# Moving work of the last chain and of the first batch in a fused MoE, retention and attention kernel

**Profiler page.** The page is one execution under the profiler, slowest core; times in us unless marked ns, Lnnn a source line. Parts: engine busy times, 40 slices in busy tenths (PEclk is TensorE's granted clock), DMA queues, the critical chain, the costliest instruction groups (busy, mean ns, idle before and its releaser), DMA issues.

```text
span 610.7 us, 11041 instructions
## 1 busy us (share of the span) xinstructions
PE 559.8 (92%) x3866; PEld 496.7 (81%) x3866; DVE 487.6 (80%) x906; ACT 284.7 (47%) x527; POOL 269.6 (44%) x237
## 2 busy tenths in 40 slices
PE   8987999999999999999999998989769788999993
PEld 8887989989998998999899888979645666666762
DVE  3698977788898878879887888888666999877475
ACT  6674546536554653654455354536212025533441
POOL 2754214042323605253462527263682756859122
PEclk9999999999999999999999999999996899988998
DMA  8910000100100110110012011102570000000001
GB/s 305 341 53 2 1 2 19 43 1 26 52 0 0 34 60 0 43 69 0 0 52 77 0 52 43 43 0 60 183 283 1 0 2 0 1 0 2 1 19 52
DMA packets 17433, 29.29 MB, mean 48 GB/s; under 512 B 1394, under 2 KB 11898, under 8 KB 17410
## 3 DMA queue, kind: packets, MB, share of 16 engines
q1 hardware_dynamic: 17410, 29.00, 13.5%
HBM read 23.36 MB, written 5.64 MB: 47 GB/s over the span
## 4 chain that ended last, share of the span: by engine, by line
PE 55%; DVE 26%; issue 10%; POOL 5%; ACT 2%; DMA 1%; DVEq 1%; SPq 0%; ACTq 0%; POOLq 0%
PE pu L304 4%; PE pu L306 4%; PE pu L305 4%; DVE state L1016 4%; PE pg L304 4%; DVE h_lo L974 4%; POOL state L508 4%; PE acc L304 4%; PE pg L306 4%; PE pg L305 4%; PE acc L305 3%; PE acc L306 3%; PE r L1711 2%; DVE kv L1024 2%; DVE ring_dve L384 2%
## 5 line engine op out<-in xcount | busy, mean ns | idle before, releaser
L989 DVE SCALAR_TENSOR_TENSOR hidden<-hidden,coef,pu 128x512 f32<-128x512 f32 x144 | 106.1, 740 | 58.2 <-PE pu L306 31.4
L796 ACT ACTIVATE hidden<-pg 128x512 f32<-128x512 f32 x144 | 85.2, 597 | 113.1 <-PE pg L306 104.3
L974 DVE TENSOR_TENSOR h_lo<-hidden,h_hi 128x512 fp32r<-128x512 f32 x136 | 126.3, 930 | 0.9
L508 POOL TENSOR_TENSOR state<-state,qT 128x512 f32<-128x512 f32 x31 | 43.2, 1393 | 140.8 <-DVE state L1016 140.8
L729 ACT ACTIVATE h_hi<-hidden 128x512 fp32r<-128x512 f32 x122 | 76.5, 627 | 43.2 <-DVE hidden L989 43.2
L304 PE MATMUL acc<-h_hi,w_hi 128*128 128x256 f32 x272 | 80.2, 295 | 7.3 <-DVE h_lo L974 7.2
L304 PE MATMUL pg<-x_hi,w_hi 128*128 (+1 forms) x270 | 81.2, 301 | 0.0
L304 PE MATMUL pu<-x_hi,w_hi 128*128 (+1 forms) x270 | 77.9, 288 | 0.5 <-DVE hidden L989 0.5
L305 PE MATMUL acc<-h_lo,w_hi 128*128 128x256 f32 x272 | 76.9, 283 | 0.0
L306 PE MATMUL acc<-h_hi,w_lo 128*128 128x256 f32 x272 | 76.8, 283 | 0.0
L305 PE MATMUL pu<-x_lo,w_hi 128*128 (+1 forms) x270 | 76.3, 283 | 0.0
(11 more groups left out here) (249 smaller groups left out, 1290.1 us busy)
## 6 DMA issues: line engine op xcount, KB each, us to landing
qkvp_scratch<-stage SPq DMA_DIRECT2D x7, 512.0 KB, 2.6
att<-qkvp_scratch SPq DMA_DIRECT2D x2, 1792.0 KB, 11.8
w_raw_third<-experts SPq DMA_DIRECT2D x2, 768.0 KB, 6.5
w_raw_fourth<-experts SPq DMA_DIRECT2D x2, 768.0 KB, 6.6
w_raw<-experts SPq DMA_DIRECT2D x2, 768.0 KB, 6.6
kq<-qkvp_scratch SPq DMA_DIRECT2D x2, 768.0 KB, 5.0
kq<-qkvp_scratch SPq DMA_DIRECT2D x2, 640.0 KB, 4.2
x_sb<-xT SPq DMA_DIRECT2D x9, 128.0 KB, 2.6
```

The costliest lines, as they stand in the source:

```text
L508: nc.gpsimd.tensor_tensor(s, s, qT[:, :].unsqueeze(1).broadcast_to((P, 2, T)), ALU.mult).then_inc(qs_done, 1)
L796: nc.scalar.activation(hidden[:, s:s + 2 * T], pg[n % 2][:, :], ACT.Silu).then_inc(silu_done, 1)
L974: vec.tensor_tensor(h_lo[:, s:s + 2 * T], hidden[:, s:s + 2 * T], h_hi[:, s:s + 2 * T].bitcast(F32), ALU.subtract).then_inc(lo_done, 1)
L989: vec.scalar_tensor_tensor(out=hidden[:, s:s + 2 * T], in0=hidden[:, s:s + 2 * T], scalar=coef[:, bass.ds(b * NE + n // 2, 1)], in1=pu[n % ...
```

**Timings so far.**

| stretch of the trace, us | what it is | TensorE busy | VectorE busy | ScalarE busy | GpSimd busy | granted clock |
|---|---|---|---|---|---|---|
| 0 to 31.25 | batch 0, to unit 10 | 27.94 | 14.77 | 20.65 | 16.38 | 1.00 |
| 31.25 to 53.80 | batch 0, to unit 17 | 16.66 | 22.17 | 13.88 | 14.37 | 1.00 |
| 53.80 to 431.00 | the seven loop batches | 367.47 | 316.79 | 193.06 | 140.33 | 1.00 |
| 431.00 to 471.20 | last chain, alone | 30.26 | 23.68 | 7.76 | 22.40 | 0.87 |
| 471.20 to 610.70 | last stage | 117.43 | 110.20 | 49.37 | 76.09 | 0.92 |

**Computes.**

```python
x = x + attn_ref(cond_ref(x, probs, shared), ...)      # x: 8 x 256 x 128
x = x + ffn_ref(cond2_ref(x, W1, b1, v, prompt_type), ...)

def cond_ref(h, gating, sg, Wg, Wu, Wd, Sg, Su, Sd):   # 8 experts and a shared one, F = 512
    outs = silu(h @ Wg[e]) * (h @ Wu[e]) @ Wd[e]       # weighted sum over e
def attn_ref(x, Wq, Wk, Wv, Wg, bg, Wo, bo, gamma, beta):
    G = swish(x @ Wg + bg)
    ret = ((Q @ K.T / scale) * decay_mask) @ V          # 16 heads of 8: linear attention with decay
    return (layernorm(ret) * gamma + beta) * G @ Wo + bo
def cond2_ref(hidden, W1, b1, v, type):                # masked softmax pooling, divided by a count
    s = tanh(hidden @ W1 + b1) @ v
    return softmax(where(mask[type], s, -inf)) @ hidden / cnt
def ffn_ref(x, ...):                                   # attention over the 8 batches, layernorm,
    ...                                                # router, one of 8 gelu experts, layernorm
```

**Patch.**

- `PLAIN` goes from 8 to 10: two more units of batch 0 take the plain down product.
- The set-up operations of units 13 to 17 of batch 0 go to units 7 to 11.
- In every chain TensorE makes k and v first, and their four products with the high part before it waits for the low part; k and v have a semaphore of their own. The pooling product goes ahead of the turn of `x2T`.
- In the last chain alone: the outer products are written to the PSUM buffers `pg`, which the scans read; the product of gamma and the centred values is made by VectorE from PSUM, in place of a copy on ScalarE and a product on GpSimd; ScalarE makes the diagonal; the low part of `w1` is made by GpSimd ahead of its last early scores; fillers are added before the last down products and the projections, and two fillers are taken away ahead of the turn of the exponentials.

```diff
-PLAIN = 8
+PLAIN = 10
...
-        cond_hi, cond_lo, kvqg_ready = sem("cond_hi"), sem("cond_lo"), sem("kvqg_ready")
+        cond_hi, cond_lo, kv_ready, qg_ready = sem("cond_hi"), sem("cond_lo"), sem("kv_ready"), sem("qg_ready")
...
+            pool.wait_ge(w1_hi_done, 1)
+            nc.gpsimd.tensor_tensor(w1_lo[:, :], w1_raw[:, :], w1_hi[:, :].bitcast(F32), ALU.subtract).then_inc(w1_lo_done, 1)
-            scale_norm(LAST)
...
-            pool.wait_ge(w1_hi_done, 1)
-            nc.gpsimd.tensor_tensor(w1_lo[:, :], w1_raw[:, :], w1_hi[:, :].bitcast(F32), ALU.subtract).then_inc(w1_lo_done, 1)
...
                 if n == 3:
-                    act.wait_ge(kvqg_ready, b)
+                    act.wait_ge(kv_ready, b)
                 if n == 4:
+                    act.wait_ge(qg_ready, b)
...
                 if n == 8:
-                    nc.scalar.activation(cenT[:, :], r1[:, 0:T], ACT.Copy).then_inc(cen_done, 1)
+                    if not last:
+                        nc.scalar.activation(cenT[:, :], r1[:, 0:T], ACT.Copy).then_inc(cen_done, 1)
+                if n == 9 and last:
+                    g = nw[:, 3 * JT:4 * JT]
+                    act.wait_ge(rstd_step, pb * (RSTEPS + JT) + RSTEPS)
+                    for j in range(JT):
+                        nc.scalar.activation(diag[:, j * P:(j + 1) * P], ident[:, :], ACT.Copy,
+                                             scale=g[:, j:j + 1]).then_inc(rstd_step, 1)
                 if n == 10 and last:
...
             def setup(n):
-                if n == 13:
+                if n == 7:
-                if n == 14:
+                if n == 8:
-                if n in (15, 16):
-                    j = n - 15
+                if n in (9, 10):
+                    j = n - 9
...
-                if n == 17:
+                if n == 11:
                 if n == 6:
...
-            def scan(m):
-                s = (m % 2) * 2 * T
+            def kv_slot(m, last):
+                return pg[m % 2][:, :] if last else kv[:, m % 2 * 2 * T:(m % 2 + 1) * 2 * T]
+            def scan(m, last):
-                                       kv[:, s:s + 512], 0.0, ALU.mult, ALU.add).then_inc(state_done, 1)
-            def outer(pb, m):
+                                       kv_slot(m, last), 0.0, ALU.mult, ALU.add).then_inc(state_done, 1)
+            def outer(pb, m, last):
-                s = (m % 2) * 2 * T
-                vec.tensor_tensor(kv[:, s:s + 512].rearrange("p (a t) -> p a t", a=2),
+                vec.tensor_tensor(kv_slot(m, last).rearrange("p (a t) -> p a t", a=2),
...
-            def rstd_end(pb):
+            def rstd_end(pb, last):
-                for j in range(JT):
-                    vec.tensor_scalar(diag[:, j * P:(j + 1) * P], ident[:, :], g[:, j:j + 1], None,
-                                      ALU.mult).then_inc(rstd_step, 1)
+                if not last:
+                    for j in range(JT):
+                        vec.tensor_scalar(diag[:, j * P:(j + 1) * P], ident[:, :], g[:, j:j + 1], None,
+                                          ALU.mult).then_inc(rstd_step, 1)
             def store_qkv(b, pb, j, last):
...
                 if n == 4:
-                    outer(pb, 0)
-                    outer(pb, 1)
+                    outer(pb, 0, last)
+                    outer(pb, 1, last)
-                    scan(0)
+                    scan(0, last)
                 if n == 5:
-                    outer(pb, 2)
+                    outer(pb, 2, last)
-                    scan(1)
+                    scan(1, last)
                 if n == 6:
-                    outer(pb, 3)
+                    outer(pb, 3, last)
-                    scan(2)
+                    scan(2, last)
                 if n == 7:
-                    scan(3)
+                    scan(3, last)
...
+                        if n == 9 and last:
+                            dve.wait_ge(sq_done, b)
+                            dve.wait_ge(gammaT_done, b)
+                            vec.tensor_tensor(gammaT[:, :], gammaT[:, :], r1[:, 0:T], ALU.mult).then_inc(scaled_done, 1)
                         if n == 9:
                         if n == 15:
...
                         if n == 12:
                     if n == 9 and not first:
-                        rstd_end(b - 1)
+                        rstd_end(b - 1, last)
...
         def _(pe):
-            def keep_busy(n):
+            def keep_busy(n, into=pu[1]):
-                    mmul(pu[1][:, :], p_hi[:, 0:P], p_hi[:, :], start=True, stop=True)
+                    mmul(into[:, :], p_hi[:, 0:P], p_hi[:, :], start=True, stop=True)
             def fill(pb, n):
...
             def chain(n, b, pb, middle=False):
                 if n == 2:
+                    fill(pb, 2)
+                    pe.wait_ge(cond_hi, b)
+                    kv_of = ((WK, r0[:, 0:T]), (WV, r0[:, T:2 * T]))
+                    for k, (at, dst) in enumerate(kv_of):
+                        mmul(dst, p_hi[:, at:at + P], c_hi[:, :], start=(k == 0), stop=False)
+                        mmul(dst, p_lo[:, at:at + P], c_hi[:, :], start=False, stop=False)
-                    for i, dst in ((WK // P, r0[:, 0:T]), (WV // P, r0[:, T:2 * T]), (WQ // P, r1[:, 0:T]),
-                                   (WGATE // P, r1[:, T:2 * T])):
+                    for k, (at, dst) in enumerate(kv_of):
+                        last = mmul(dst, p_hi[:, at:at + P], c_lo[:, :], start=False, stop=(k == 1))
+                    last.then_inc(kv_ready, 1)
+                    for i, dst in ((WQ // P, r1[:, 0:T]), (WGATE // P, r1[:, T:2 * T])):
-                    last.then_inc(kvqg_ready, 1)
+                    last.then_inc(qg_ready, 1)
                 if n == 3:
...
                 if n == 12 and not middle:
+                    mmul(r2[0:A, 0:T], projw[:, WPOOL:WPOOL + A], x2T[:, :], start=True, stop=True).then_inc(pre_ready, 1)
-                    mmul(r2[0:A, 0:T], projw[:, WPOOL:WPOOL + A], x2T[:, :], start=True, stop=True).then_inc(pre_ready, 1)
                 if n == 13:
                 if n == 15:
-                    fill(pb, 5)
+                    fill(pb, 3)
...
                     if n == UNITS - 1 and not first and not last:
+                    if last and n == 0:
+                        pe.wait_ge(h_done, B * UNITS - 1)
+                        keep_busy(5, pu[0])
```

**Forecast.** TensorE paced batch 0 up to unit 9, then VectorE was nearly full; the last chain's steps count in full. Batch 0 4.5, chain 6.1 and loop 1.5 us sum to 12.1 us less: 603.6 us, range 598.5 to 609.

**After the run.** The edit saved 1.5% of the run time.

The changed kernel took 604.89 us, the median of 4 runs (604.37 to 605.61), against 614.06 us (612.36 to 616.46) for the kernel before: a ratio of 0.9849, 95% interval 0.9805 to 0.9892, or 9.2 us less. The profiled span fell from 610.7 to 603.2 us, 7.5 us; that is less than 9.2 us because the profiled execution of the kernel before, 612.51 us, was one of its shorter ones.

A forecast was written before the change was run, and what follows sets the result against it.

The forecast's parts named there:

- both places of the gain: Batch 0 and the last chain: TensorE has idle time in both; 4.5 us and 6.1 us less were forecast.
- VectorE's load in batch 0: Units 8 to 17: nine steps at 2.3 us save 6.4 us; set-up operations overrun at units 7 to 10, leaving 4.5 us.
- k and v first: Last chain: the copy of v no longer waits for all twelve projection products and starts about 1.1 us earlier.
- In the loop the same edit: Loop: TensorE is busy 367 of 377 us, so earlier k and v can give little: 1.5 us.
- The outer products in PSUM: Last chain: scans slowed beside GpSimd get part back with input in PSUM; with GpSimd's own slow product, 1.3 us.
- The gamma product: Last chain: on GpSimd behind its scores it ended at 457.79, the broadcast product at 456.14; moving it gives 1.6 us.
- The copy dropped: Last chain: the copy dropped from ScalarE and the diagonal moved there together give 0.5 us.
- A clock that falls less: Last chain: a clock that falls less gives 0.5 us.
- The step that failed: Last chain: the pooling product first and two fillers fewer give 1.1 us.
- its way to end slower: Set-up operations at units 7 to 10 delay hidden values; GpSimd's earlier `w1` product delays scores and softmax: 619 us, slower chance 0.02.
- The last stage: After the last chain: it follows the chain and only shifts, with no gain of its own.

**Why the prediction was right, and where one of its steps missed.**

The forecast was a faster kernel at 603.6 us (598.5 to 609), by 12.1 us from a base of 615.7. The kernel took 604.89 us, 9.2 us less than 614.06 (1.5%). The direction and both places of the gain were right. That the time came within 1.3 us is in part luck: the gain was 2.9 us smaller than forecast while the base, with a fourth run, was 1.6 us lower, and inside the sum a chain that gained more than forecast made up for steps that gained less or lost.

**The main cause: VectorE's load in batch 0.** In the kernel before, the small set-up operations stood at units 13 to 17, where VectorE also makes the low part of every unit; TensorE waited 5.9 us for low parts. With both moves of the change it waited 1.2 us, and unit 2 of batch 1 came 4.80 us earlier. With batch 0 put back and the rest of the change kept, the kernel was 0.7% faster than before (ratio 0.993, 0.9895 to 0.9966) where the full change was 1.5% faster, so about half of the result is batch 0's. The prediction gave it 4.5 us: 6.4 us for nine steps at 2.3 us each, less what the set-up operations would overrun. Both parts are in the trace. Units 8 to 17 took 20.8 us, 6.4 us less than before, and units 2 to 8, where the first set-up operations now stand, took 14.92 instead of 13.80 us, 1.1 us more; another 0.4 us went between unit 17 and unit 2 of batch 1.

**The two moves in batch 0 need each other.** The prediction priced them as one, and did not say what each would do alone. With the ten plain groups alone, unit 17 came 40.88 us after unit 2 against 40.93 us before, a gain of nothing: VectorE had idle time at those units already, and the set-up operations at units 13 to 16 still stopped TensorE for 5.8 us. With the set-up operations moved alone, the steps from unit 9 to 11 took 4.1 and 4.6 us instead of 2.3 and 2.5 us, since low parts were still made there; unit 17 came 0.7 us earlier, and batch 1 started no earlier (47.20 us against 47.24 us). The plain groups make room where the set-up operations go. How much of the 4.80 us takes both moves is less sure: in the trace with the set-up operations moved alone TensorE ran at half its clock for 3.33 us, which cost it about 1.7 us (estimated from that row), and each half was traced once.

**k and v first: right.** The forecast was 1.1 us; the stretch from the last low part to the first outer product went from 5.71 to 4.55 us, 1.16 us. In the loop the same edit was given 1.5 us, and that term was too large: the loop's stretch shrank by 0.36 us, where TensorE was busy for 367 of 377 us and so had little idle time to win. No run puts this edit back alone.

**The outer products in PSUM: right, but sized too small.** The forecast was 1.3 us. With them put back into SBUF the stretch from the first outer product to the square of the centred values grew from 9.57 to 11.62 us: 2.05 us. The second scan went from 1.21 to 1.87 us, and GpSimd's third product from 1.29 to 2.09 us.

**The gamma product: right.** The forecast was 1.6 us and the wait that went away was 1.65 us. That its place in GpSimd's order was the cause, and not GpSimd's speed, is shown by the product put back on GpSimd ahead of its scores: the gated norm started 0.27 us later than in the changed kernel, the time of the extra copy. The copy dropped (0.28 us) and the diagonal on ScalarE (0.57 us) gave 0.85 us against the 0.5 us forecast. A clock that falls less was given 0.5 us; as far as `x2T`, the chain's output behind the output projection, that came: the projection ran at full clock and the stretch from the gated norm to `x2T` shrank by 0.52 us. Behind `x2T` the clock did the opposite.

**The step that failed: the stretch behind `x2T`.** The prediction gave 1.1 us for the pooling product ahead of the turn of `x2T` and for two fillers fewer. The stretch from `x2T` to the last batch's first q, k, v grew by 2.59 us instead. Up to the turn of the exponentials nothing was lost: the masks ahead of them started 4.67 us behind `x2T` against 4.21 us before, held up by VectorE's first early product, but with two fillers fewer the turn of the exponentials began 6.27 us behind `x2T`, against 6.33 us before. The loss lies behind that turn. The copy of its result stands in VectorE's order behind the second early product, and started 1.19 us later than before; and from that copy to q, k, v the work took 1.40 us more, with TensorE at half its clock, behind a wait of 2.97 us: its first product there took 2.08 us instead of 1.16 us. The cause is GpSimd's `w1` product, put ahead of its scores: GpSimd idled 8.34 us until `w1` had been loaded and copied, and then did its scores while VectorE did its own, whose two products grew from 1.72 and 0.95 us to 2.66 and 2.35 us. With only that order undone, the second product was 0.95 us and the stretch 11.34 us, so 2.3 of the 2.6 us came back: 1.58 us by the earlier copy, 0.72 us behind it, where less of the work fell into half clock. The prediction had named GpSimd's order in its way to end slower, but looked for the damage in the scores and the softmax, and had no term for it in the sum. Whether the two fillers taken away had a part in TensorE's wait and in the lower clock is not shown, since no run puts them back. The mean clock of the stretch misleads here: it was 0.63 before and 0.75 after, but before, the low part lay ahead of the last products, and after, on them.

How one engine holds up the other can be read from the ends of their operations. GpSimd's `w1` product runs from 448.65 to 451.01 us; VectorE's product, from two inputs in SBUF, starts in the trace at 449.30 and ends at 451.96, 0.95 us after GpSimd's end. The scan in the kernel with outer products in SBUF ends at 438.51, 1.08 us after the end of GpSimd's product at 437.43. Alone the two take 1.09 and 1.21 us. So each ends behind GpSimd's end by its own time less 0.13 to 0.14 us, as it would if it waited for GpSimd's operation and then ran at its own speed. The Trainium skill's page SBUF — State Buffer, section Who interferes with whom, says that a VectorE instruction with two SBUF inputs contends with a GpSimd instruction that reads SBUF, and that one with at most one SBUF input, outside the two-port modes, does not contend; its section Summary: rules for kernel authors says that of the two the second to issue is blocked fully until the first finishes. The traces agree: the same scan took 1.21 us beside GpSimd with one of its inputs in PSUM.

**The last stage** was forecast only to shift; it took 140.66 us against 139.50 us. Over eight traces, those of the two kernels and of the six experiments, it took from 138.30 to 142.08 us, with a granted clock of 0.96 in one of the shortest (138.36 us) and 0.90 in the longest. The 1.16 us lie within that spread, and no cause in the change is shown for them.

**What to carry to other kernels.**

Look for the operation that the engine behind waits for: taking work from VectorE where it was idle gave nothing, and moving work to where it also had low parts to make gave next to nothing. Two moves that share the same slack are priced together, by the wait that they remove (here TensorE's 5.9 us). When an operation is moved up in the order of an engine, look at what it waits for and at what will then run late beside the neighbour: a wait of 8 us that costs its own engine nothing can push its work beside an engine that is on the path. Where GpSimd and VectorE must overlap, try one of VectorE's inputs in PSUM; in this chain of four scans it was worth 2.05 us.

**What the runs showed of the hardware that had not been expected.**

- The set-up operations on eight columns are not slow in themselves: they took 0.16 to 0.23 us with GpSimd idle, and up to 1.27 us beside it. The prediction counted up to 1.20 us for each. In the kernel before, GpSimd's mask products start 0.2 us after the set-up operation that they wait for, and set-up operations beside them end when they end. The timeline of the kernel before shows it: the set-up operation that starts at 49.03 us ended at 50.23, 0.02 us after the first of GpSimd's products below, and the one that starts at 50.26 ended at 51.34, 0.02 us after the second:

```profile
49.05 1.16 POOL L527 TENSOR_TENSOR mask_now<-mask_now,mask_part 128x512 bf16<-128x512 bf16 x1
...
50.26 1.08 DVE L961 SCALAR_TENSOR_TENSOR cnt<-sel_d,const,cnt 128x8 f32<-128x8 f32 x1
50.28 1.04 POOL L524 TENSOR_TENSOR mask_part<-masks_sb,sel_d 128x512 bf16<-128x512 bf16 x1
```

- Waits of TensorE of the same length were followed by different clocks. In the kernel before a wait of 2.6 us for a low part, ahead of the end of batch 0, was followed by a granted clock of 1.00 (from 53.10 to 56.20 us); with the ten plain groups alone the same wait was followed by 3.02 us at 0.50, that is at 1.2 GHz instead of 2.4, and batch 1 came 1.3 us later. With the set-up operations moved alone a wait of 2.19 us was followed by 3.33 us at 0.50. The first product behind the wait, before and with the ten plain groups:

```profile
53.16 0.39 PE L304 MATMUL acc<-h_hi,w_hi 128*128 128x256 f32 x1 [2.61 <-DVE h_lo L974]
```

```profile
54.58 0.58 PE L304 MATMUL acc<-h_hi,w_hi 128*128 128x256 f32 x1 [2.62 <-DVE h_lo L974]
```
